# Sixteen rows of the first ring piece as a load of their own, ahead of all other loads

**Profile.** One profiled execution on the slowest core, in us unless ns is written; L12 is line 12 of the kernel. 1 busy time (PEld: TensorE's weight loads), 2 busy tenths in 40 slices (PEclk: granted clock), 3 DMA queues, 4 the chain that ended last, 5 costly groups with the idle time before them and its releaser, 6 DMA issues.

```text
span 129.1 us, 8297 instructions
## 1 busy us (share of the span) xinstructions
PE 98.1 (76%) x2793; PEld 95.2 (74%) x2793; DVE 62.6 (49%) x196; ACT 63.8 (49%) x179; POOL 59.3 (46%) x194
## 2 busy tenths in 40 slices
PE   1019918995696995993895749889998969799990
PEld 0029918994696994992894749889998969699980
DVE  0010065464363763660453766467575736466542
ACT  3070022564574673670565617467575636467550
POOL 4000021564374674670563517466576646467540
PEclk9999965799999999999599999999999999999999
DMA  3989989889899899898898998999899999999963
GB/s 105 496 365 491 423 365 537 377 365 548 365 400 514 365 514 400 365 548 365 365 548 365 434 480 365 480 445 436 352 457 423 411 451 387 441 414 408 401 230 122
DMA packets 3632, 52.70 MB, mean 408 GB/s; under 512 B 416, under 2 KB 1056, under 8 KB 1840
## 3 DMA queue, kind: packets, MB, share of 16 engines
q1 hardware_dynamic: 3632, 52.70, 96.4%
HBM read 52.04 MB, written 0.66 MB: 408 GB/s over the span
## 4 chain that ended last, share of the span: by engine, by line
DMA 56%; PE 32%; issue 3%; DVE 3%; ACT 2%; POOL 1%; SPq 0%; POOLq 0%; ACTq 0%; DVEq 0%
DMA ring<-x_piece 51%; PE main_ps L316 26%; DMA first<-x_first 4%; PE b_ps L308 4%; PE a_ps L308 2%; POOL weights L202 1%; ACT main_ps L227 1%; ACT short_floats L211 0%; DVE inverse L251 0%; DVE divisor L250 0%; DVE main_ps L281 0%; DVE result_category L254 0%; DVE decade_mean L254 0%; DVE result_person L254 0%; DVE is_zero L249 0%
## 5 line engine op out<-in xcount | busy, mean ns | idle before, releaser
L316 PE MATMUL main_ps<-weights,floats 128*64 128x65 f32 x2736 | 89.6, 229 | 19.2 <-POOL weights L202 10.3
L316 PEld LDWEIGHTS main_ps<-weights,floats 128*64 128x64 f32 x2736 | 87.2, 142 | 21.6 <-POOL weights L202 11.7
L202 POOL COPY weights<-ring 128x64 f32 x171 | 58.0, 343 | 64.6 <-SPq L152 31.2
L218 ACT CAST floats<-ring 128x192 f32 x171 | 58.5, 352 | 55.8 <-SPq L152 24.8
L267 DVE CAST floats<-ring 128x320 f32 x171 | 56.5, 340 | 46.5 <-PE main_ps L316 21.9
L308 PE MATMUL a_ps<-first_weights,first_floats 128*128 128x195 f32 x8 | 2.9, 548 | 7.5 <-ACT short_floats L211 7.5
L308 PEld LDWEIGHTS a_ps<-first_weights,first_floats 128*128 128x128 f32 x8 | 2.5, 330 | 7.8 <-issue 7.8
L281 DVE COPY main_ps<-b_ps 128x260 f32<-128x260 f32 x1 | 0.4, 437 | 9.6 <-PE b_ps L308 9.6
L209 ACT CAST first_floats<-first 128x2048 f32<-128x2048 int32 x1 | 1.9, 1898 | 4.5 <-DMA first<-x_first 4.5
L308 PEld LDWEIGHTS b_ps<-first_weights,first_floats 128*128 128x128 f32 x24 | 4.0, 254 | 0.0
L308 PE MATMUL b_ps<-first_weights,first_floats 128*128 128x65 f32 (+1 forms) x24 | 3.8, 331 | 0.0
(11 more groups left out here) (34 smaller groups left out, 8.3 us busy)
## 6 DMA issues: line engine op xcount, KB each, us to landing
ring<-x_piece SPq DMA_DIRECT2D x7, 4608.0 KB, 22.6
ring<-x_piece SPq DMA_DIRECT2D x1, 3744.0 KB, 20.4
ring<-x_piece SPq DMA_DIRECT2D x1, 2880.0 KB, 19.8
ring<-x_piece SPq DMA_DIRECT2D x1, 2592.0 KB, 21.6
ring<-x_piece SPq DMA_DIRECT2D x1, 2304.0 KB, 21.9
ring<-x_piece SPq DMA_DIRECT2D x1, 1728.0 KB, 23.1
first<-x_first SPq DMA_DIRECT2D x1, 1280.0 KB, 5.7
ring<-x_piece SPq DMA_DIRECT2D x1, 1152.0 KB, 23.6
```

The lines of the kernel that those rows point to most:

```text
L202: nc.gpsimd.tensor_copy(slot_weights[s][:, 0:FACTORS], ring[:, r % RING_ROUNDS, s * CHUNK:s * CHUNK + FACTORS].bitcast(F32)).then_inc(read ...
L218: nc.scalar.copy(slot_floats[s][:, BY_DVE:BATCH], ring[:, r % RING_ROUNDS, s * CHUNK + FACTORS + BY_DVE:(s + 1) * CHUNK]).then_inc(ready[s ...
L316: last = nc.tensor.matmul(main_ps[h:h + FACTORS, j, :], idx[:, j * P + h:j * P + h + FACTORS], w, start=False, stop=False, skip_group_chec ...
```

**Timings so far.**

| what | value |
|---|---|
| time, median of 3 runs | 132.0 us (131.84 to 132.06) |
| time of the profiled execution | 131.33 us |
| its span | 129.1 us |
| TensorE matmul busy | 98.1 us (76%) |
| VectorE / ScalarE / GpSimd busy | 62.6 / 63.8 / 59.3 us |
| DMA engines, share of the span | 96.4%, 52.70 MB |
| chain that ended last: ring loads / ring matmuls | 51% / 26% |

**Reference program.**

```python
def _norm_rows(emb, s):
    mask = s != 0
    safe = jnp.where(mask, s, jnp.ones_like(s))
    return jnp.where(mask[:, None], emb / safe[:, None], emb)
...
decades = _norm_rows(d @ W_dec, jnp.sum(d, axis=1))
movies = m @ W_mov
decades = _norm_rows(decades, jnp.sum(m, axis=1))
categories = _norm_rows(c @ W_cat, jnp.sum(c, axis=1))
persons = _norm_rows(p @ W_per, jnp.sum(p, axis=1))
companies = _norm_rows(q @ W_com, jnp.sum(q, axis=1))
return jnp.concatenate([decades, movies, categories, persons, companies], axis=1)
```

**Modification.** The first ring piece has 128 rows of 36,864 bytes. Its first 16 rows become a transfer of their own, issued before `x_first` and `x_short`; the other 112 rows are issued where the whole piece was. Both add to the same semaphore, so the piece counts as landed at 32 instead of 16.

```diff
+LEAD = 16
...
         def _(sp):
+            def load(i, begin, end):
+
+                p = PIECES[i]
+                at = p.first % RING_CHUNKS * CHUNK
+                return sp.dma_start(ring[begin:end].rearrange("p r c -> p (r c)")[:, at:at + p.n * CHUNK],
+                                    x_pieces[i][begin:end])
+
+            load(0, 0, LEAD).then_inc(loaded[0], 16)
             sp.dma_start(first[:], x_first).then_inc(first_loaded, 16)
             sp.dma_start(short[:], x_short).then_inc(short_loaded, 16)
...
-                sp.wait_ge(loaded[i], 16)
+                sp.wait_ge(loaded[i], 32 if i == 0 else 16)
...
-                at = p.first % RING_CHUNKS * CHUNK
-                sp.dma_start(ring[:].rearrange("p r c -> p (r c)")[:, at:at + p.n * CHUNK], x_pieces[i]
-                             ).then_inc(loaded[i], 16)
+                load(i, LEAD if i == 0 else 0, P).then_inc(loaded[i], 16)
```

**After the run.** New time over old: 1.0826, so slower.

The kernel became slower: 142.38 us (142.09 to 143.23, 6 runs) after, 131.92 us (131.13 to 132.27, 6 runs) before. The two medians lie 10.5 us apart. The ratio, taken over the pairs of runs, is 1.0826, with a 95% interval of 1.0791 to 1.0861. The profiled execution after took 142.49 us, its span is 140.2 us.

What follows compares the result with a forecast made beforehand. The prediction took the DMA transfers to bound the kernel, with TensorE waiting for ring pieces. Starting the stream 0.57 us earlier was to give 132.0 - 0.6 = 131.4 us, range 130.9 to 132.15.

Steps and rivals of the forecast that it cites:

- With one long row of 36,864 bytes on each engine, an engine has work for about 1.35 us: Start of the load stream: the lead keeps each engine busy at 430 to 441 GB/s while rows of x_first are prepared.
- The bytes are the same in all: Whole load stream: the split adds no bytes, and the added issue of 0.38 us delays nothing that starves later.
- the gap between 2 and 3 us: Early loads: engines only 0.43 busy at 154 GB/s, so about 0.57 us of the stream is lost, which the lead recovers.
- a start-up cost of whichever transfer comes first: Start of the load stream: if this explains the gap, nothing is gained, 132.0 us; within 0.2% had chance 0.27.
- `x_first` lands 0.8 us later: Load behind the lead: 0.59 MB go ahead, 1.4 us less what the gap gives back, so later than 6.48 us.
- what the stream of loads loses at its start is paid in full at the end: Load stream to kernel end: TensorE waits for pieces, so a stream earlier by 0.57 us ends the kernel equally earlier.
- the second transfer and its place cost nothing: Issue of the loads: the added issue takes 0.38 us but stands ahead of nothing that starves later.
- that delay vanished: Leading blocks and first ring products: the later x_first costs nothing at the end, as TensorE catches up by 40.52 us.
- The way named to the slower side: Early loads: the lead meets the start-up cost and x_first the 0.57 us gap again, 132.6 us; slower had chance 0.09.

**Why the prediction was wrong.**

It forecast 131.4 us, faster by 0.6 us; measured were 142.38 us, slower by 10.5 us. The main cause of the loss: the first piece is split by rows, and neither part is then written at the full rate. A packet of the sixteen leading rows took 4.52 us instead of 1.37 us, and the other 112 rows moved 274 GB/s where the whole piece moved 432. Split by columns instead, into two parts that both reach all 128 partitions, with the same bytes ahead and the same number of transfers, the kernel took 131.9 us (131.3 us before, in the same comparison). That the destination partitions set the speed is shown for the sixteen rows; for the 112 it is argued from them.

- **Failed: "With one long row of 36,864 bytes on each engine, an engine has work for about 1.35 us".** This took the rate of 128-row loads for any load. A packet of the lead, the sixteen rows that go ahead, took 4.52 us. With the same 16 rows loaded as an extra into partitions 0 to 15, and the first piece whole, the kernel took 137.2 us and a packet 4.27 us; into partitions 0, 8, ..., 120, with nothing else changed, 134.9 us and 2.51 us. These are 3.1 and 1.8 times the 1.37 us of a packet at full rate. The expectations of the spread load and of the two halves are added up from rows that share a port; no run shows such ports, and what the runs showed in their place are the packets of 4.27 and 2.51 us, and of 2.86 us with two halves of 64 rows.
- **Failed: "The bytes are the same in all", so the remaining 112 rows had no price in the sum.** They moved 274 GB/s where the whole piece moved 432. Over 16.4 us that is 16.4 x (1 - 274/432) = 6.0 us lost, and 215 instead of 430 GB/s over the next 1.2 us add 0.6 us. The lead cost about 3.6 us beyond its bytes: `x_first`, the load behind it, landed 5.0 us later, and 1.4 us of that are the bytes that went ahead. Together this makes 10.2 us of the 11.2 us between the two profiled executions (10.5 us between the medians); the rest is not placed. Two halves of 64 rows, in the piece's old place, took 144.3 us and 2.86 us for a packet, so neither an uneven share of seven rows for each engine nor the start at partition 16 is what makes such parts slow. How the rows of the partial transfers were dealt out to the engines is in no trace. Why 112 rows, which miss only sixteen partitions, are slowed this much stays open, as no run changed their destination alone.
- **Failed: the gap between 2 and 3 us comes from 128 rows reaching the engines slowly, and a lead fills it.** The DMA share of 0.43 in that microsecond was read as idle engines, but it counts packets where they start. Eight rows of `x_first` that started before 2 us, at about 1.2 us each, were still running. Of the sixteen leading rows five started only after 2 us (184 GB/s from 2 to 3 us), so they did not give every engine work at once. With a lead of two chunks for all 128 partitions, which avoids the slow writes, the engines moved 203 GB/s in that microsecond, against 154 GB/s before, at a share of 0.82 with slow packets. The kernel took 131.9 us, ratio 1.0021 (0.9983 to 1.0059). The prediction had named this, a start-up cost of whichever transfer comes first, as its case of no gain. What makes the first packets slow was not tried.
- **Wrong in size: `x_first` lands 0.8 us later.** It landed 5.0 us later (11.5 instead of 6.48 us), as it stood behind the slow packets.
- **Right: what the stream of loads loses at its start is paid in full at the end.** The last long wait for a ring piece was 25.18 us long after and 25.19 us before, and began 11.2 us later. Right too in that the second transfer and its place cost nothing. With the lead by columns `x_first` landed 1.9 us later (the engine that waits for it began at 8.41 instead of 6.50 us), and that delay vanished, as forecast. With both row parts put back in the piece's place the kernel still took 143.4 us.
- **The way named to the slower side** (132.6 us, the start-up paid twice) was not what happened.

**What to carry to other kernels.**

Cut a load along its free dimension, not by partitions: two chunks of all 128 partitions ahead cost nothing that could be measured here (ratio 1.0021), sixteen partitions ahead cost some 3.5 us beyond their bytes, and the 112 that were left another 6.6 us. A full DMA share is no proof of a full rate (a share of 1.07 came with 274 GB/s here): read the GB/s beside it, and divide the one by the other to get the time of a packet. Nor is a low share proof of idle engines, where packets that started earlier still run (between 2 and 3 us it was 0.43 before the change, with rows of some 1.2 us each still under way). A gap at the start of a stream is worth filling only when it is known whether the engines lack work or are slow in what they have.

**What the runs showed of the hardware.**

That the remainder suffers even more than the lead was not expected: 112 of 128 partitions, with the sixteen engines at a share of 1.07, ran at 274 GB/s against 432. Two halves of 64 rows, which leave no partition out between them, did no better, at 227 GB/s and a share of 1.10. The 112 rows, which leave out an eighth of the partitions, thus cost more here (6.6 us) than the sixteen that went ahead (some 3.6 us beyond their bytes).
